# One-hots compared with a row kept in PSUM, an edge value carried in the one-hot, and node products over 128 rows, in a two-layer graph network

### Which function is being tuned?

```python
def layer0(h, src, dst, edge_attr, distances, z, mult, ...):
    gate = silu(edge_attr @ W1.T + b1) @ W2.T + b2
    gate = gate + sum(emb[z[src]] * (emb[z[dst]] @ adaptW.T), -1, keepdims=True)
    cw = where(distances < 6, 0.5 * (cos(pi * distances / 6) + 1), 0)
    msg = gate * h[dst] * (cw * mult[dst])[:, None]
    agg = segment_sum(msg, src, N) / clip(segment_sum(mult[dst], src, N), 1e-8)[:, None]
    return layernorm(h + agg) * gamma + beta

def layer1(x, norm, weight1, weight2, bias1, bias2, src, dst, rel):      # 8 relations
    h1 = relu(einsum('ni,rij->nrj', x, weight1) + bias1)
    h2 = einsum('nrj,rjo->nro', h1, weight2)
    return relu(segment_sum(h2[src, rel] * norm, dst, N) + bias2)

x = layernorm(x + layer0(x, ...))
x = layernorm(x + layer1(x, ...))
```

### What was edited?

The row 0 to 127, with which the one-hots are compared, is copied to PSUM once in each layer and read from there. In layer 0 this holds for `in_block`, whose row was bf16 and is now f32, and for `in_node`; the two copies lie in the banks of `ps_rank` and `ps_emb`. In layer 1 one comparison over 8 x 128 columns becomes eight `tensor_scalar` instructions of 128 columns that compare and multiply by the edge's value; the product `msg` and its semaphores are gone, PE multiplies the gathered rows themselves, and a slot is free when its sum is done. In the node stage the weights and the transposed nodes stand on 128 rows, of which those beyond 48 or 96 are zero.

```diff
 # layer0_edges
+        ps_iota = ps_emb[:, 2 * P:3 * P]
+        ps_iota_blocks = ps_rank[:, 2 * P:2 * P + BINS]
...
                 v.scalar_tensor_tensor(in_node[:, tt.s, :, :], back[:, tt.u, :, MW].unsqueeze(2).broadcast_to([P, SUM_TILES, P]),
                                        c["first_of"][:, bass.DynSlice(tt.b, 1)],
-                                       c["iota_rowf"][:].unsqueeze(1).broadcast_to([P, SUM_TILES, P]),
+                                       ps_iota.unsqueeze(1).broadcast_to([P, SUM_TILES, P]),
...
-                v.tensor_tensor(in_block[:], c["iota_bf"][:, 0:BINS].unsqueeze(1).broadcast_to([P, TILES, BINS]),
+                v.tensor_tensor(in_block[:], ps_iota_blocks.unsqueeze(1).broadcast_to([P, TILES, BINS]),
...
+            v.tensor_copy(ps_iota_blocks, c["iota_rowf"][:, 0:BINS]).then_inc(zeroed, 1)
+            v.tensor_copy(ps_iota, c["iota_rowf"][:]).then_inc(zeroed, 1)
+            v.wait_ge(zeroed, 4)
 # layer0_nodes
-        x1T = sb("x1T", [H, 2, NS])
-        h1T = sb("h1T", [2 * H, 2, PAIRS, NS])
+        x1T = sb("x1T", [P, 2, NS])
+        h1T = sb("h1T", [P, 2, PAIRS, NS])
...
+            v.memset(x1T[:], 0.0).then_inc(wb_zero, 1)
+            v.memset(h1T[:], 0.0).then_inc(wb_zero, 1)
             v.memset(c["wb"][:], 0.0).then_inc(wb_zero, 1)
...
-            act.wait_ge(wb_zero, 1)
+            act.wait_ge(wb_zero, 3)
 # layer1_edges, POOL
                         wait_in_loop(pool, c, turn_row_ready, i * SLOTS + s + 1)
-                        wait_in_loop(pool, c, rows_used, i * SLOTS + s + 1)
+                        wait_in_loop(pool, c, sum_ready, i * SLOTS + s - (SLOTS - 1))
 # layer1_edges, PE
+        def pe_windowed(pe):
+            with pe.Fori(0, NG // SLOTS) as i:
+                for u in range(SLOTS):
+                    wait_in_loop(pe, c, onehot_ready, i * SLOTS + u + 1)
+                    wait_in_loop(pe, c, rows_in[u], i * (16 * TILES) + 16 * TILES)
+                    for k in range(TILES):
+                        last = pe.matmul(ps_sum[u % 2][:, 0:H], same[:, u % 2, k, :], rows_of[:, u, k, :],
+                                         start=(k == 0), stop=(k == TILES - 1))
+                    last.then_inc(sum_ready, 1)
 # layer1_edges, DVE
-                v.tensor_tensor(same[:, s, :, :], c["iota_rowf"][:].unsqueeze(1).broadcast_to([P, TILES, P]),
-                                own[:, 0, :].unsqueeze(2).broadcast_to([P, TILES, P]), ALU.is_equal).then_inc(onehot_ready, 1)
-                v.wait_ge(rows_in[u], i * (16 * TILES) + 16 * TILES)
-                v.tensor_tensor(msg[:, s, :, :], rows_of[:, u, :, :], own[:, 1, :].unsqueeze(2).broadcast_to([P, TILES, H]),
-                                ALU.mult).then_inc(onehot_ready, 1)
+            def weights(g, s):
+                for k in range(TILES):
+                    own = c["pack_all"][:, bass.DynSlice(g, 1), :, k:k + 1].rearrange("p g r k -> p r (g k)")
+                    last = v.tensor_scalar(same[:, s, k, :], ps_iota, own[:, 0, :], own[:, 1, :], ALU.is_equal, ALU.mult)
+                last.then_inc(onehot_ready, 1)
...
 # program
-            "wa": sb("wa", [H, RELS * H]), "ba": sb("ba", [2 * H, 1]), "wb": sb("wb", [2 * H, RELS // 2, 2 * H]),
+            "wa": sb("wa", [P, RELS * H]), "ba": sb("ba", [2 * H, 1]), "wb": sb("wb", [P, RELS // 2, 2 * H]),
```

More of the change, by code:

```diff
@@ L215, in _ @@
                              (c["beta"][:], t["beta"].partition_broadcast(P)),
-                             (c["bias2"][:], t["bias2"].partition_broadcast(P)), (c["wa"][:], t["wa"]),
+                             (c["bias2"][:], t["bias2"].partition_broadcast(P)), (c["wa"][0:H, :], t["wa"]),
                              (c["powers"][:], t["powers"]),
@@ L250, in _ @@
             st.then(v.memset(c["w2b"][:], 0.0))
+            st.then(v.memset(c["wa"][:], 0.0))
             settle()
@@ L260, in _ @@
             st.then(v.tensor_copy(c["iota_rowf"][:], c["iota_row"][:]))
-            st.then(v.tensor_copy(c["iota_bf"][:], c["iota_row"][:]))
             st.then(v.tensor_copy(c["dumpf"][:], c["dump"][:]))
@@ L392, in _ @@
         def _(act):
-            act.wait_ge(step, 4)
+            act.wait_ge(step, 5)
             act.wait_ge(dist_clamped, 1)
@@ L801, in turn @@
                     load_back(sp, tt)
-            sp.wait_ge(zeroed, 2)
+            sp.wait_ge(zeroed, 4)
             all_turns(sp, turn, lambda first: landed(sp, first))
@@ L849, in turn @@
                                ACT.Copy).then_inc(source_ready, 1)
-            act.wait_ge(zeroed, 2)
+            act.wait_ge(zeroed, 4)
             all_turns(act, turn, lambda first: None)
@@ L940, in late @@
                 last.then_inc(sum_ready, 1)
-            pe.wait_ge(zeroed, 2)
+            pe.wait_ge(zeroed, 4)
             types(0)
@@ L1622, in take_x1T @@
                 act.wait_ge(x1T_in_psum, j * 2 + h + 1)
-                act.activation(x1T[:, h, :], ps_t[:, 0:NS], ACT.Copy).then_inc(x1T_ready, 1)
+                act.activation(x1T[0:H, h, :], ps_t[:, 0:NS], ACT.Copy).then_inc(x1T_ready, 1)
             def turn(j, i, s, last=False):
@@ L1630, in turn @@
                         act.wait_ge(h1_in_psum, j * (2 * PAIRS) + h * PAIRS + q + 1)
-                        act.activation(h1T[:, h, q, :], ps_h1[:, q % 2, :], ACT.Relu, bias=c["ba"][:]).then_inc(h1_ready, 1)
+                        act.activation(h1T[0:2 * H, h, q, :], ps_h1[:, q % 2, :], ACT.Relu, bias=c["ba"][:]).then_inc(h1_ready, 1)
                     if h == 0:
@@ L1745, in layer1_edges @@
         ps_sum = [ctx.enter_context(nc.psum_tensor(f"e1_ps_sum{s}", [P, 512], F32)) for s in range(2)]
+        ps_iota = ctx.enter_context(nc.psum_tensor("e1_ps_iota", [P, 512], F32))[:, 0:P]
         edges_in = [sem(f"edges_in{s}") for s in range(2)]
@@ L1750, in layer1_edges @@
         turn_row_ready = sem("turn_row_ready")
-        rows_used = sem("rows_used")
         zeroed = sem("zeroed")
@@ L1795, in pool_all, with fetch @@
             if windowed:
-                with pool.Fori(0, NG // SLOTS) as i:
+                def fetch(s):
+                    for k in range(TILES):
+                        nc.gpsimd.indirect_dma_start(rows_of[:, s, k, :], None, t["h2"],
+                                                     bass.IndirectOffsetOnAxis(ap=turn_row[s][:, k:k + 1], axis=0)).then_inc(rows_in[s], 16)
+                for s in range(SLOTS):
+                    wait_in_loop(pool, c, turn_row_ready, s + 1)
+                    fetch(s)
+                with pool.Fori(1, NG // SLOTS) as i:
                     for s in range(SLOTS):
                         wait_in_loop(pool, c, turn_row_ready, i * SLOTS + s + 1)
-                        wait_in_loop(pool, c, rows_used, i * SLOTS + s + 1)
-                        for k in range(TILES):
-                            nc.gpsimd.indirect_dma_start(rows_of[:, s, k, :], None, t["h2"],
-                                                         bass.IndirectOffsetOnAxis(ap=turn_row[s][:, k:k + 1], axis=0)).then_inc(rows_in[s], 16)
+                        wait_in_loop(pool, c, sum_ready, i * SLOTS + s - (SLOTS - 1))
+                        fetch(s)
                 return
@@ L1834, in act_all, with pe_tables @@
                                    ACT.Copy).then_inc(summed_ready, 1)
-        def pe_all(pe, windowed):
+        def pe_windowed(pe):
[7 more added lines that the diff above has]
+                    last.then_inc(sum_ready, 1)
+        def pe_tables(pe):
             with pe.Fori(0, NG // 2) as i:
@@ L1842, in pe_all @@
                     for k in range(TILES):
-                        at = 0 if windowed else k * H
-                        last = pe.matmul(ps_sum[s][:, at:at + H], same[:, s, k, :], msg[:, s, k, :],
-                                         start=(k == 0 or not windowed), stop=(k == TILES - 1 or not windowed))
+                        last = pe.matmul(ps_sum[s][:, k * H:(k + 1) * H], same[:, s, k, :], msg[:, s, k, :], start=True, stop=True)
                     last.then_inc(sum_ready, 1)
@@ L1863, in windowed_sums @@
         def windowed_sums(v):
-            def messages(g, s, u, i):
-                own = c["pack_all"][:, bass.DynSlice(g, 1), :, :].rearrange("p g r k -> p (g r) k")
-                v.tensor_tensor(same[:, s, :, :], c["iota_rowf"][:].unsqueeze(1).broadcast_to([P, TILES, P]),
-                                own[:, 0, :].unsqueeze(2).broadcast_to([P, TILES, P]), ALU.is_equal).then_inc(onehot_ready, 1)
-                v.wait_ge(rows_in[u], i * (16 * TILES) + 16 * TILES)
-                v.tensor_tensor(msg[:, s, :, :], rows_of[:, u, :, :], own[:, 1, :].unsqueeze(2).broadcast_to([P, TILES, H]),
-                                ALU.mult).then_inc(onehot_ready, 1)
-                v.wait_ge(onehot_ready, g * 2 + 2)
-                v.sem_inc(msg_ready, 1)
-                v.sem_inc(rows_used, 1)
+            def weights(g, s):
+                for k in range(TILES):
```

(15 more changed lines are left out.)

### Where does the old version spend its time?

How to read it: one execution, slowest core, us unless ns; L and a number is a source line. 1 busy time by engine, 2 the same in 40 slices (tenths; PEclk the granted TensorE clock), 3 DMA queues, 4 the chain that set the end, 5 groups by cost and what they waited for, 6 DMA issues and landing times. The chain is left out here.

```text
span 9916.8 us, 163306 instructions
## 1 busy us (share of the span) xinstructions
PE 5841.4 (59%) x48548; PEld 5036.6 (51%) x48548; DVE 4757.4 (48%) x8504; ACT 2150.9 (22%) x5528; POOL 6769.5 (68%) x6472
## 2 busy tenths in 40 slices
PE   3766678888888888887989633333333333333332
PEld 3555556666666666666986433333333333333332
DVE  7766677777777777776443111221222212212123
ACT  0444444444444444443003100000000000000000
POOL 0777777777777777777000377777777777777776
PEclk9888888888888888887555555555555555555555
DMA  3433344444444444444221111111111111111111
GB/s 115 112 101 103 102 113 121 120 122 120 121 121 122 120 120 123 119 119 103 61 86 51 35 19 18 18 19 19 18 19 19 19 18 19 19 19 19 19 19 25
DMA packets 563955, 682.09 MB, mean 69 GB/s; under 512 B 198467, under 2 KB 425563, under 8 KB 562331
## 3 DMA queue, kind: packets, MB, share of 16 engines
q1 hardware_dynamic: 342875, 497.92, 19.6%
q0 software_dynamic: 206848, 162.58, 8.8%
q10 hardware_dynamic: 14144, 20.52, 0.6%
HBM read 565.14 MB, written 115.30 MB: 69 GB/s over the span
## 5 line engine op out<-in xcount | busy, mean ns | idle before, releaser
L1801 POOL DMA_INDIRECT e_rows_of<-h_rows,e_turn_row x3232 | 3303.5, 1022 | 1852.7 <-issue 984.6
L813 POOL DMA_INDIRECT sorted_rows<-e_row,e_place x3232 | 3461.2, 1071 | 1244.1 <-issue 982.7
L1844 PE MATMUL e_ps_sum<-e_msg,e_same 128*128 128x48 f32 x6464 | 1462.1, 413 | 2845.3 <-DVEq L1872 2845.3
L1844 PEld LDWEIGHTS e_ps_sum<-e_msg,e_same 128*128 128x128 f32 x6464 | 1409.0, 330 | 2898.6 <-issue 2898.6
L1869 DVE TENSOR_TENSOR e_msg<-e_rows_of,pack_all 128x384 f32<-128x384 f32 x404 | 227.4, 563 | 2926.9 <-DMA e_rows_of<-h_rows,e_turn_row 2926.9
L1822 ACT ACTIVATE e_turn_row<-row_all 128x8 int32 x400 | 83.3, 208 | 4170.2 <-DMA e_rows_of<-h_rows,e_turn_row 4170.2
L827 ACT ACTIVATE e_gated<-e_ps_gate,e_cw_adapt,cw_all 128x48 f32<-128x48 f32 x3232 | 956.8, 408 | 39.0 <-DVE e_cw_adapt L970 37.6
L836 ACT ACTIVATE e_type_row<-e_ps_z 119x1024 bf16<-119x1024 f32 x404 | 413.7, 1024 | 2135.4 <-PE e_ps_z L898 2108.2
L884 PE MATMUL e_ps_z<-e_is_high,z_table 104*128 104x512 bf16 x808 | 315.3, 481 | 926.2 <-DVE e_is_high L954 924.3
L929 PE MATMUL e_ps_emb<-e_back,e_in_node 128*128 128x49 f32 x5920 | 710.7, 275 | 0.0
L865 PEld LDWEIGHTS e_ps_gate<-w2b,silu 113*128 113x128 f32 x3232 | 611.9, 271 | 152.6 <-issue 137.6
(11 more groups left out here) (193 smaller groups left out, 7822.5 us busy)
## 6 DMA issues: line engine op xcount, KB each, us to landing
e_ids<-ids SPq DMA_DIRECT2D x808, 256.0 KB
e_back<-sorted_rows SPq DMA_DIRECT2D x400, 250.0 KB
e_attr<-in_attr SPq DMA_DIRECT2D x808, 80.0 KB
e_ids<-ids SPq DMA_DIRECT2D x404, 128.0 KB
sorted_rows<-e_row,e_place POOLq DMA_INDIRECT x3232
e_rows_of<-h_rows,e_turn_row POOLq DMA_INDIRECT x3232, 2.4
e_window<-window_rows SPq DMA_DIRECT2D x404, 60.8 KB
h_rows<-n_h ACTq DMA_DIRECT2D x26, 768.0 KB, 3.5
```

Of the source, the lines that this page charges most:

```text
L813: nc.gpsimd.indirect_dma_start(t["sorted_rows"], bass.IndirectOffsetOnAxis(ap=place[tt.u][:, k:k + 1], axis=0), row[:, tt.u, k, :], None). ...
L1801: nc.gpsimd.indirect_dma_start(rows_of[:, s, k, :], None, t["h2"], bass.IndirectOffsetOnAxis(ap=turn_row[s][:, k:k + 1], axis=0)).then_inc ...
L1844: last = pe.matmul(ps_sum[s][:, at:at + H], same[:, s, k, :], msg[:, s, k, :], start=(k == 0 or not windowed), stop=(k == TILES - 1 or not ...
```

### How fast was the old version?

| what | us |
|---|---|
| time, median of 3 runs (lowest, highest) | 9934.22 (9929.84, 9963.56) |
| the profiled execution: its own time / its span | 9918.57 / 9916.8 |
| busy over the span: POOL, PE, DVE, ACT | 6769.5, 5841.4, 4757.4, 2150.9 |
| layer 0 turns, 250 to 4650: POOL / PE / DVE busy | 3413.83 / 3427.82 / 3319.10 of 4400 |
| late sums of layer 0, 4800 to 4900: PE busy, granted clock | 100.00 of 100, 0.50 |
| node stage, 5180 to 5200: PE busy, granted clock | 19.96 of 20, 0.50 |
| node stage: start of one half step to the start of the next (5200.69, 5215.89) | 15.20 |
| layer 1, 6000 to 9500: POOL / PE / DVE busy | 2696.40 / 1192.38 / 705.71 of 3500 |

### Did it help?

Faster: a run takes 6.6% less time than it did.

| | us |
|---|---|
| before, median of 4 (lowest, highest) | 9936.33 (9929.84, 9963.56) |
| after, median of 4 (lowest, highest) | 9287.18 (9285.82, 9290.12) |
| after / before | 0.9342, 95% interval 0.9329 to 0.9355 |
| span of the profiled execution, before / after | 9916.8 / 9288.3 |

What follows compares the result with a forecast made beforehand. POOL's indirect DMAs with their issue gaps were taken to bound both edge layers. Layer 1's 265, layer 0's 240 and the node stage's 50 less 5 for memsets sum to 550 us, so 9385 us, range 9250 to 9560.

Steps and rivals of the forecast that it cites:

- Layer 1: Edge layer 1: 3232 gathers at 0.94 us make 3038 us instead of 3303.5, so 265 us go.
- Layer 0: Edge layer 0: of 375 us of holds on POOL's scatters, 240 us (160 to 330) are given back.
- two thirds: Layer 0: share of the 375 us of holds given back, since message product and 16-bit compares still hold; put at 240 us.
- The step that was mis-sized: Node stage, 26 half steps of 15.2 us at clock 0.50: 50 us counted, less 5 us for new memsets.
- even odds: Node stage: chance that the clock rises to full and a half step falls to about 10 us, 130 us less.
- The way to slower that was priced: Layer 0: `in_block`, `in_node` doubled by PSUM banks PE writes; 400 us more, about 10070 us; slower by over 0.5%: 0.04.

### Why was the prediction right, and where a size was off?

The forecast was 550 us less, 9385 us; the kernel went from 9936.33 to 9287.18 us, 649 us less. The main cause is that POOL's indirect DMAs, which bound both edge layers, are no longer held by DVE's one-hot comparisons once the row that these read stands in PSUM: 219.8 us of the 628.5 us by which the profiled spans differ lie in layer 0 and 254.4 us in layer 1. The second cause is the node stage, 153.2 us, where TensorE's granted clock went from 0.50 (1.2 GHz) to 1.00 (2.4 GHz).

- Layer 1 was forecast at 265 us, from the 1022 ns of a mean gather against 944 ns of an undisturbed one, and measured 254.4 us. With the row in PSUM as the only edit to the kernel before, the mean gather fell to 945 ns and the time by 242 us. So neither the dropped product nor the split of the comparison is needed for it. The eight short compares, busy for 1066 us in all where comparison and product took 720 us, cost nothing, because DVE waits most of each turn of 10 us.
- Layer 0 was forecast at 240 us and measured 219.8 us. The forecast said "two thirds" of 375 us of holds, which would be 250. The trace of the kernel before bears 240 out: the scatters that end with `in_node` or `in_block` lose 141 and 101 us there. Both sums are gone in the kernel after, and some 20 us came back as longer holds elsewhere: beside the 16-bit compares and around the message product scatters lose 145 us where they lost 124. With both rows back in SBUF and all else of the change kept, the mean scatter went from 1003 ns to 1067 ns and the last scatter came 208 us later. In four kernels whose layer 0 was left as before, the last scatter started at 4696.0 to 4705.2 us, against 4709.9 here, so differences under 14 us say nothing.
- The step that was mis-sized is the node stage. The prediction said that rows alone don't settle the clock, since the late sums run on 128 rows, 100% busy, at 0.50; it took even odds on 130 us, which would be 65, and counted 50 us, less 5 us for the memsets. The late sums are indeed still at 0.50 after the change, but in the node stage the rows did settle it: with that part alone the clock was at 0.99 and the time fell by 145 us. The late sums (104 in the trace) were a poor witness, since they differ from the node stage in more than rows; what keeps them at 0.50 no run here shows. The memsets delay the first product by 4.7 us, as forecast (25.9 us after the last late sum before, 30.6 us after). Between first and last start of a 512-column matmul the stage went from 386.1 to 237.0 us, so the full effect was 149 us, where 130 had been worked out from half steps of about 10 us; with the clock up they took 8.94 us (5002.49 to 5011.43).
- The first product of the node stage, the one on 48 rows, is the one that matters. With it alone on 128 rows the kernel took 9766.64 us against 9920.81 us; with the second alone, 9834.35 us, with the clock going up and down once in most half steps. Each of these was measured once.
- The way to slower that was priced, comparisons stretched to double by reading PSUM banks that PE writes, did not occur: `in_block` took 983 ns where it had taken 984, `in_node` 1548 where it had taken 1557. Its price of 400 us was also too high: DVE is busy for 8.3 us in a turn of 11 us, and 2.5 us more would have made 10.8, not 12.

The Trainium skill, page "SBUF — State Buffer", section "SBUF: two separate sides", says that VectorE and GpSimd share a pair of SBUF ports under an exclusive lock: a VectorE instruction takes it in a two-port fast mode, or with two SBUF inputs, and then only against a GpSimd instruction that reads SBUF; whichever starts first keeps it to its end, and the other waits. For indirect DMAs the runs agree: the same 1.21 us comparison goes with a gather of 1.71 us when both inputs are in SBUF and of 0.94 us when one is in PSUM. The order counts too: in the kernel before, 380 of the 404 products `msg`, with two SBUF inputs, started within 0.25 us after a gather had started, and none of those gathers was long. That VectorE waits in its turn the trace doesn't bear out: `msg` took 557 to 630 ns, though the gather beside it ran on for 0.7 us and more.

The Trainium skill, page "TensorE: Matmul & The Clock Gate", section "What's actually happening", says that the clock follows how busy the array has been. By the profile's busy share it doesn't here: 99.77 us of 100 busy at 0.50 with 48 and 96 rows, 87.38 us of 100 busy at 1.00 with 128 rows. What the page counts as busy no run here shows.

### What carries over to other kernels?

When GpSimd issues indirect DMAs on the critical path, compare the mean of these instructions with their median. If the mean is higher, look in the timeline at what DVE runs beside the long ones: their end stands at a fixed distance (here 0.82 us) after the end of the instruction that holds them. A constant operand of that instruction may move to PSUM. This cost the comparisons of 800 to 1280 columns no time here, but the 128-column ones took 401 ns instead of 340. Mean less median, times their number, is the most that can be won: here 254 us were won of 265 where nearly every hold was one comparison's, and 220 of 375 where others held as well.

Where dense matmuls run at half clock on few contraction rows, try padding with rows of zeros. Here it cost memsets of 4.7 us and next to no matmul time: at the same clock of 1.00 the 512-column matmul took 589 ns on 48 rows and 592 ns on 128. Try it on the product with the fewest rows first, and test it in the stage itself rather than inferring from another one.

### What did the runs show of the hardware that wasn't expected?

- With rows of zeros added in the node stage, the granted clock went from 0.50 to 1.00: a 512-column f32 matmul on 48 rows took 1057 ns in the node stage before and on 128 rows, of which 80 are zero, 592 ns.
- Matmuls on 48 rows ran at the upper clock too: with only the second product on 128 rows, the clock rose during that product, and the 48-row matmuls that followed had a median of 589 ns.
- The late sums, 128 x 128 weights with 49 columns a matmul and 100% busy, stayed at 0.50 for the 434 us after the last scatter in all eight kernels.
- Whether an indirect DMA is held depends on which instruction starts first: all 305 gathers that started 0.15 to 1.00 us after a comparison of two SBUF tensors were held to its end, and none of the 380 that started up to 0.25 us before a product of two SBUF tensors was.
- The f32 comparison of 128 columns took a median of 401 ns with its row in PSUM and 340 ns with it in SBUF.
